# Moving two small per-tile copies from Pool to VectorE in a mixture-of-experts stage

### Which function is being tuned?

```python
x = x + ga * attn(h)
h = layernorm(x) * (1 + cb) + sb
logits = h @ router_w.T + expert_bias
top_w, top_idx = top_k(softmax(logits), 4);  top_w /= sum(top_w)
g = einsum('bsh,khe->bske', h, gate_proj)
u = einsum('bsh,khe->bske', h, up_proj)
out = einsum('bske,keh->bskh', silu(g) * u, down_proj)
x = x + gb * sum(out[top_idx] * top_w)
```

### Which lines change?

VectorE now makes the two copies of tile t, between its low part of x(t+1) and its product mid(t), with the waits that Pool had for them and a load of the tile's expert number. Pool keeps the scatter, a small operation with a counter of its own (`apart`) ahead of it, and one wait before the stage.

```diff
--- before.py
+++ after.py
@@ -225,7 +225,7 @@
             "slots_made", "home_in", "ends_made", "found_made", "found_turned", "tiles_made", "scattered",
             "gu_in", "dn_in", "gw_hi", "gw_lo", *(f"xt_in{r}" for r in range(XR)), "x_turned", "xT_hi", "xT_lo", "gu_done", "silu_done", "mid_done",
             "m_turned", "mT_hi", "mT_lo", "down_done", "y_made", "home_made", *(f"y_out{r}" for r in range(YR)),
-            "gap_made", *(f"back{i}" for i in range(CH)), "gb_in", "o_sum", "o_gated", "o_made", "o_out")}
+            "gap_made", *(f"back{i}" for i in range(CH)), "gb_in", "o_sum", "o_gated", "o_made", "o_out", "apart")}
 
 
 
@@ -1239,11 +1239,18 @@
                 split(xT_lo[:, q, :, :].rearrange("p k n -> p (k n)"), ps_d[:, q, 0:HID],
                       xT_hi[:, q, :, :].rearrange("p k n -> p (k n)")).then_inc(s["xT_lo"], 1)
 
-            def step(t, par, what):
-                par %= 2
+            def step(t, place, what):
+                par = place % 2
                 if "X" in what:
                     x_lo(t + 1, 1 - par)
                 if "G" in what:
+                    r = place % XR
+                    e = dve.value_load(tile_e[0:1, bass.ds(t, 1)], min_val=0, max_val=E - 1)
+                    dve.wait_ge(s[f"xt_in{r}"], t * (16 // XR) + (16 - 16 // XR * r))
+                    if not (isinstance(t, int) and t < YR):
+                        dve.wait_ge(s[f"y_out{r}"], t * (16 // YR) - 16 // YR * r)
+                    dve.tensor_copy(y_gate[:, r:r + 1], xt[:, r, bass.ds(e + HID, 1)])
+                    dve.tensor_copy(y_home[:, r:r + 1], xt[:, r, HID + E:ROW]).then_inc(s["home_made"], 1)
                     dve.wait_ge(s["silu_done"], t + 1)
                     if not (isinstance(t, int) and t < 2):
                         dve.wait_ge(s["m_turned"], t - 1)
@@ -1400,25 +1407,21 @@
             over_pairs(pool, pair)
 
             def step(t, place, what):
-                if "G" in what:
-                    r = place % XR
-                    e = pool.value_load(tile_e[0:1, bass.ds(t, 1)], min_val=0, max_val=E - 1)
-                    pool.wait_ge(s[f"xt_in{r}"], t * (16 // XR) + (16 - 16 // XR * r))
-                    if not (isinstance(t, int) and t < YR):
-                        pool.wait_ge(s[f"y_out{r}"], t * (16 // YR) - 16 // YR * r)
-                    pool.tensor_copy(y_gate[:, r:r + 1], xt[:, r, bass.ds(e + HID, 1)])
-                    pool.tensor_copy(y_home[:, r:r + 1], xt[:, r, HID + E:ROW]).then_inc(s["home_made"], 1)
                 if "D" in what:
                     n, r, rival = t - 2, (place - 2) % YR, (place - 2 - SUMS) % YR
                     pool.wait_ge(s["home_made"], t - 1)
                     if not (isinstance(n, int) and n < SUMS):
                         pool.wait_ge(s[f"y_out{rival}"], (n - SUMS) * (16 // YR) + (16 - 16 // YR * rival))
-                    wait_apart(pool, s["y_made"], t - 1)
+                    if not (isinstance(n, int) and n < 1):
+                        pool.wait_ge(s["apart"], n)
+                    pool.wait_ge(s["y_made"], t - 1)
+                    pool.tensor_tensor(carry_g[:, 0:1], half[:, 0:1], half[:, 0:1], ALU.add).then_inc(s["apart"], 1)
                     pool.indirect_dma_start(ys_dram[(place - 2) % SUMS], bass.IndirectOffsetOnAxis(y_home[:, r:r + 1], 0), y_sb[:, r, :], None,
                                             bounds_check=TOK + P - 1, compute_op=ALU.add).then_inc(s[f"y_out{r}"], 16)
 
             pool.wait_ge(s["zeroed"], 16 * ZEROINGS)
             pool.wait_ge(s["tiles_made"], 2)
+            pool.wait_ge(s["scattered"], 16 * CH * TOPK)
             over_tiles(pool, step)
```

### Where does the old version spend its time?

The page is one execution under the profiler, slowest core; times in us unless marked ns, Lnnn a source line. Parts: engine busy times, 40 slices in busy tenths (PEclk is TensorE's granted clock), DMA queues, the critical chain, the costliest instruction groups (busy, mean ns, idle before and its releaser), DMA issues.

```text
span 771.9 us, 14691 instructions
## 1 busy us (share of the span) xinstructions
PE 588.8 (76%) x3272; PEld 496.9 (64%) x3273; DVE 529.8 (69%) x1488; ACT 381.6 (49%) x788; POOL 455.1 (59%) x619
## 2 busy tenths in 40 slices
PE   5779888798859778877887983303999999999910
PEld 3667667686737676666676762202899889898810
DVE  5758898659998648997758998884444444444417
ACT  2547764546544526643435756341555555555510
POOL 0346844517536846635864645773688788878840
PEclk9879999779989779998769998555999999999965
DMA  5411200080101120101120382953466666666659
GB/s 197 144 54 42 77 8 1 1 299 1 56 16 43 38 91 0 55 0 37 51 70 1 129 308 63 290 181 109 78 110 112 104 109 109 106 111 107 98 118 359
DMA packets 57952, 74.95 MB, mean 97 GB/s; under 512 B 7208, under 2 KB 45352, under 8 KB 57904
## 3 DMA queue, kind: packets, MB, share of 16 engines
q1 hardware_dynamic: 43312, 54.97, 22.4%
q0 software_dynamic: 14592, 19.44, 15.3%
HBM read 43.90 MB, written 30.49 MB: 96 GB/s over the span
## 4 chain that ended last, share of the span: by engine, by line
DVE 27%; DMA 23%; PE 22%; issue 13%; POOL 7%; ACT 3%; POOLq 2%; SPq 1%; DVEq 1%; ACTq 0%
DMA ys_dram<-y_sb,y_home 20%; POOL xs_dram L1390 4%; PE ps_m L458 4%; DVE acc L1057 4%; PE ps_m L460 4%; PE ps_m L459 4%; DVE qe L1039 4%; DVE kvwo_lo L849 3%; DVE kvwo_hi L954 2%; PE ps_d L458 2%; DVE rn L1048 2%; PE ps_m L517 2%; DVE sk_lo L849 1%; POOL carry_g L296 1%; PE ps_d L460 1%
## 5 line engine op out<-in xcount | busy, mean ns | idle before, releaser
L1293 POOL TENSOR_TENSOR sq_lo<-qe,sq_hi 128x512 fp32r<-128x512 f32 x64 | 84.4, 1318 | 135.1 <-ACT sq_hi L676 135.0
L1417 POOL DMA_INDIRECT ys_dram<-y_sb,y_home x80 | 126.3, 1579 | 30.6 <-issue 30.6
L458 PE MATMUL ps_d<-kvwo_hi,sq_hi 128*128 128x258 f32 x256 | 81.6, 319 | 37.8 <-DVE acc L1057 11.4
L458 PEld LDWEIGHTS ps_d<-kvwo_hi,sq_hi 128*128 128x128 f32 x256 | 49.9, 195 | 66.1 <-issue 35.5
L1057 DVE SCALAR_TENSOR_TENSOR acc<-ps_d,rn,acc 128x256 f32<-128x256 f32 x180 | 81.7, 481 | 9.7 <-DVE rn L1048 0.3
L1390 POOL DMA_INDIRECT xs_dram<-x_sb,pair_slots x64 | 71.2, 1112 | 16.8 <-issue 15.8
L849 DVE TENSOR_TENSOR xT_lo<-ps_d,xT_hi 128x256 fp32r<-128x256 f32 x80 | 33.9, 424 | 65.7 <-ACT xT_hi L676 65.7
L676 ACT ACTIVATE sq_hi<-qe 128x512 fp32r<-128x512 f32 x64 | 40.4, 631 | 70.1 <-DVE qe L1039 64.4
L459 PE MATMUL ps_d<-kvwo_lo,sq_hi 128*128 128x258 f32 x256 | 74.0, 289 | 0.0
L460 PE MATMUL ps_d<-kvwo_hi,sq_lo 128*128 128x258 f32 x256 | 73.9, 289 | 0.0
L458 PE MATMUL ps_q<-gu_hi,xT_hi 128*128 x160 | 65.7, 411 | 0.0
(11 more groups left out here) (196 smaller groups left out, 1888.2 us busy)
## 6 DMA issues: line engine op xcount, KB each, us to landing
xt<-xs_dram SPq DMA_DIRECT2D x80, 136.5 KB, 2.5
gu_raw<-w_gu SPq DMA_DIRECT2D x16, 448.0 KB, 8.6
x_sb<-x_in SPq DMA_DIRECT2D x8, 512.0 KB, 3.7
ys_dram<-wst SPq DMA_DIRECT2D x16, 256.0 KB, 3.1
y_all<-ys_dram SPq DMA_DIRECT2D x16, 256.0 KB, 6.2
dn_raw<-w_down SPq DMA_DIRECT2D x16, 224.0 KB, 4.4
xs_dram<-filler SPq DMA_DIRECT2D x17, 136.5 KB, 2.3
wst<-wqT SPq DMA_DIRECT2D x8, 256.0 KB, 3.2
```

Source lines behind the costliest of these rows:

```text
L458: pe.matmul(dst, l_hi, r_hi, start=first, stop=False)
L1293: pool.tensor_tensor(sq_lo[:, h % 2, :], qe[:, h % 2, :], sq_hi[:, h % 2, :].bitcast(F32), ALU.subtract).then_inc(s["sq_lo"], 1)
L1417: pool.indirect_dma_start(ys_dram[(place - 2) % SUMS], bass.IndirectOffsetOnAxis(y_home[:, r:r + 1], 0), y_sb[:, r, :], None, bounds_check ...
```

### How long did it take before?

| | us |
|---|---|
| median of 3 runs | 776.29 (775.98 to 779.36) |
| profiled execution | 773.63 |
| its span in the profile | 771.9 |
| PE / DVE / ACT / POOL busy over the span | 588.8 / 529.8 / 381.6 / 455.1 |
| POOL, 80 indirect scatters into `ys_dram` | 126.3 busy, 1.579 each |
| PE busy in 680 to 700 us | 19.77 of 20 |
| DVE busy there | 9.17 of 20 |
| POOL busy there | 16.06 of 20 |

### What was predicted before the run?

It took the scatter pair, 2.46 us a tile, to bound the kernel before, and a three-tile loop of 7.1 to 7.4 us after; 2.43 a tile over 80 tiles saves about 3 us: 773 us, 766 to 781.

### Faster or slower?

Slower: a run takes 2.0% more time than it did.

| | before | after |
|---|---|---|
| median, us | 776.13 (4 runs) | 791.60 (4 runs, 790.15 to 793.18) |
| ratio | 1 | 1.0202 (95% interval 1.0152 to 1.0252) |
| span of the profiled execution | 771.9 | 788.3 |
| first to last issue of a scatter into `ys_dram` (timeline) | 543.84 to 741.99: 198.15 | 543.70 to 758.67: 214.97 |

The change makes the kernel slower by 2%. The expert tiles alone take 16.8 us more, and the whole span takes 16.4 us more, so the loss lies in the expert tiles: 79 steps of 2.51 us became 79 of 2.72. Nothing before or behind them has to be looked at.

The account below looks back on a forecast made before the run.

Parts of the forecast that it names:

- this loop: Expert tiles: the loop from scatter landing through VectorE, TensorE and Pool, closed by the change; 2.37 to 2.47 us a tile, taken as 2.43.
- The pair of scatters into one buffer: Expert tiles before the change: two scatters into one sum buffer take 4.92 us, 2.46 a tile, and bound the kernel.
- 2.39 us a tile at best in steady flow: TensorE's gate and up products in the expert tiles: a pace of 2.39 us a tile that it can't go under.
- From the scatter of t-4 to the start of mid: First part of the new loop: landing 3.81 us, then two copies and the start of mid 0.3 to 0.45.
- From the start of mid to the end of mT_lo: Next part of the new loop, from mid to the end of mT_lo: 0.31+0.42 us.
- The down product: TensorE's step of the new loop behind mT_lo, for tile t-1: about 1.0 us.
- y_sb with its wait: Step of the new loop between the down product and Pool's issue: 0.65 us, wait included.
- Pool's issue: Pool's step of the new loop, issuing the scatter of t-1 behind y_sb: 0.6 to 0.7 us.
- The sum: All terms of the new loop added up: 7.1 to 7.4 us for three tiles, 2.37 to 2.47 a tile.
- The way to the slower side: Handovers cost VectorE and Pool 0.1 us more at four or five steps: loop 7.7 us, kernel 782; slower by over 0.5%: 0.22.

### Why was the prediction wrong?

It forecast 773 us, a small gain, and 791.6 came. The main cause of the outcome: VectorE's wait for the landing of the scatter four tiles back now stands in front of mid(t), the product of silu and the up half of tile t, which started behind it in all 80 tiles, and closes a loop over three tiles (landing, copies, mid, mT_lo, down product, y_sb, scatter, landing) that takes 8.20 us, 2.73 a tile against 2.51 before. With the same copies in the same place, but waiting for the landing eight tiles back, the kernel took 771.2 us beside 773.7 for the kernel before: the loss was gone. The wait alone, added to the kernel before, cost 0.93%; the rest of the 2.02% came with the copies between wait and mid, since with the wait in place and the copies moved out behind mT_lo it was 1.10%.

The prediction had this loop, and named it as what decides. Its steps, one by one:

- *The pair of scatters into one buffer bounds the kernel before, at 2.46 us a tile.* Right as to the chain, but by a little only, since TensorE was nearly as slow. From 540 to 746 us 75.4% of the chain of waits was put down to these transfers, and in 39 of the 45 tiles in which the landing two tiles back is on record (of 60) the scatter was issued less than 1.3 us after it. But the expert stage, from the first scatter's issue to the last, took 2.51 us a tile, and when the copies left that loop and no other took its place (VectorE's copies with eight columns, waiting for the landing eight tiles back), it went from 198.15 to 195.28 us only, 2.47 a tile. The windows of 580 to 700 us show what stood next to it, in the kernel before and then in that with eight columns (stretch, length, and busy us of PE, PEld, DVE, ACT, POOL, then the granted clock, DMA share and GB/s):

```profile
580.00:700.00 120.00, 118.14 (x773) 107.53 (x772) 55.02 (x144) 68.36 (x194) 97.42 (x193) 1.00 0.68 108
```

```profile
580.00:700.00 120.00, 118.77 (x774) 107.88 (x773) 63.10 (x241) 68.08 (x193) 84.68 (x97) 1.00 0.63 109
```

TensorE was busy for 118.1 of 120 us and could give 2.39 us a tile at best in steady flow, which the prediction read rightly but took for a floor that was not yet reached. In the kernel before it was reached in most steps: from 593.92 to 614.08 us eight tiles took 20.16, five of them at 2.37 to 2.43 and three, at the turn of the unrolled loop, at 2.59 to 2.87. The Trainium skill, in Perfetto Trace Analysis, section Identifying the Most-Contended Engine, says to judge TensorE's headroom by the arithmetic it achieves or by the share of its weight loads, and not by busy matmuls. Here the loads point the same way as the matmuls: 107.5 of 120 us in the kernel before. After the change, the same window:

```profile
580.00:700.00 120.00, 112.93 (x703) 97.80 (x702) 54.21 (x219) 63.13 (x176) 76.73 (x87) 1.00 0.61 99
```

Every engine is less busy than before, TensorE too, at a full granted clock (1.00) in all three stretches: what holds the tiles is a loop of delays from engine to engine, not an engine that is full.

- *From the scatter of t-4 to the start of mid 4.1 to 4.3 us.* Right: 4.20.
- *From the start of mid to the end of mT_lo, the low part of the turned mid, 0.73.* Right: 0.72.
- *The down product about 1.0 and y_sb with its wait 0.65.* This is the step that failed most. From the end of mT_lo to the end of y_sb, the scaled result, it took 2.34 us on average, 0.69 more than the 1.65 of the sum. The sum took TensorE as an engine that comes at once. In the quickest tiles the down product did start 0.14 us after its mT_lo; the mean was 0.73, as it stands in TensorE's order behind the gate and up products of a later tile: that of tile 38, for one, started at 646.16, 1.24 us after its mT_lo was ready. The trace of the kernel before showed this already: there the same stretch took 2.92 us on average.
- *Pool's issue 0.6 to 0.7.* Too small: 0.95 from the end of y_sb (mostly 0.88). From the start of Pool's small operation to the issue it is 0.70 in most tiles; the sum left out the handing over from y_sb ahead of it, 0.18 in most.
- *The sum, 7.1 to 7.4 us for three tiles.* Its terms add up to 7.09 to 7.34. Measured 8.20, and 7.86 with the wait alone: 0.69 of the difference lies in the down product and y_sb, 0.25 to 0.35 in Pool's issue. The way to the slower side was named (a tenth more at each handing over, 7.7 us and 782 us for the kernel), but with too little weight and with too small a price: against its own 2.46 a tile, 2.57 over 80 tiles comes to 785.
- *No price was set on the loss of slack.* Before, VectorE ran ahead of the scatters and Pool behind y_sb by 1.66 us on average, so that a late step of one could be taken up by the other. After, mid waits for the landing and the scatter for y_sb, and a late step is handed round: 2.73 us a tile, more than either TensorE's 2.39 or the 7.1 to 7.4 us over three. How much of the loss that makes is argued and not shown; with eight columns Pool stood only 1.13 us behind y_sb, and nothing was lost.

A second way round can be ruled out. The copies also free the tile's rows for the next load, so a late copy could hold back TensorE's turning of a later tile. But in the kernel after, the rows had landed at least 1.65 us before TensorE turned them (45 of 60 tiles on record), in the kernel before 0.04 us in the closest one.

From the scatter of t-4 to mid(t) the copies bring 0.35 us over the wait alone. The traces divide most of it, by the tiles whose landing is on record: from landing to mid passed 0.27 us (median) and 0.02 with the wait alone; the first copy starts 0.14 after the landing (median) and mid about as long behind it.

What stays open: the landings on record took 3.91 us after the change and 3.78 with the wait alone, and no run shows why. Four copies more, put between the wait and mid, moved mid by 0.18 us and the stage by 1.6 us; the time, 1.0214 of the kernel before, can't be told from that of the change.

### What carries over to other kernels?

When work moves to another engine, its waits move with it, and hold back what stands behind them in that engine's program: find the operation that follows, and whether it ran ahead of that wait before. The Trainium skill says in Trainium Architecture — The Big Picture, section What this means for kernel authors, that a matmul on TensorE "doesn't block a copy on VectorE unless you put a semaphore between them"; the change put one between a scatter and VectorE's next product, and 56.7 of 120 us of VectorE's waiting show it. Price a loop that closes over n tiles with every engine in it at its mean delay, not its shortest. More slack was cheap here: a ring of eight columns in place of four (0.998 of the time before), or the same wait and copies at the end of VectorE's step (0.9985), took all of the loss away.

### What did the runs show of the hardware?

A copy of one column took 0.154 us on VectorE in the kernel after and 0.347 on Pool in the kernel before (means, 580 to 700 us). On VectorE it starts 0.07 us after the copy ahead of it, before that has ended. In the kernel whose copies waited for the landing eight tiles back, long met by then, the first copy still started some 0.6 us after the operation ahead of it, put down to nothing but issue. Between the two the trace lists, on VectorE's sequencer, the load of the expert number, 0.31 us (median) and up to 0.64, then register operations and the waits.

TensorE stands longer ahead of the next tile's turning after the change: 11.6 us of 120, 3.2 before, put down to issue. In one turn of the loop, tile 37's low part mT_lo, which the down product of that tile waits for, ended at 642.78 us; TensorE's sequencer went on at 642.82. The trace lists on it, one after another, the register operations of that product, the branch of the loop (0.21 us), the load of the next expert number (0.31) and more register operations, and tile 41 was turned at 644.53, with TensorE idle for the last 0.64 us. So a late mT_lo held back the turning of a later tile as well; this is read from one turn of the loop, and no run isolates it.
